# Attention on one core: 8 of a batch's 48 probability blocks transposed by VectorE in 32x32 tiles, their tiles moved by GpSimd and by DMA

**Profile.** One profiled execution on the slowest core, in us unless ns is written; L12 is line 12 of the kernel. 1 busy time (PEld: TensorE's weight loads), 2 busy tenths in 40 slices (PEclk: granted clock), 3 DMA queues, 4 the chain that ended last, 5 costly groups with the idle time before them and its releaser, 6 DMA issues.

```text
span 2335.2 us, 55151 instructions
## 1 busy us (share of the span) xinstructions
PE 2305.9 (99%) x19258; PEld 2120.7 (91%) x19258; DVE 1811.3 (78%) x4502; ACT 1510.3 (65%) x3431; POOL 996.6 (43%) x1055
## 2 busy tenths in 40 slices
PE   9999999999999999998999999999999999999998
PEld 7888888888888888887999999999999999999998
DVE  6777787777777887777778778687787786877867
ACT  5889999888899998887434444444444444444443
POOL 3222333123223322230446555555574655655655
PEclk9999999999999999999999999999999999999999
DMA  7456656655566566563313021121120211202101
GB/s 202 105 143 157 168 150 151 150 135 128 139 159 168 148 152 152 135 151 91 109 28 85 9 63 49 33 58 37 39 73 8 77 37 30 83 12 59 53 15 34
DMA packets 228145, 220.41 MB, mean 94 GB/s; under 512 B 122912, under 2 KB 168480, under 8 KB 227872
## 3 DMA queue, kind: packets, MB, share of 16 engines
q1 hardware_dynamic: 226272, 215.64, 36.6%
q10 hardware_dynamic: 1600, 1.25, 0.3%
HBM read 78.39 MB, written 25.17 MB: 44 GB/s over the span
## 4 chain that ended last, share of the span: by engine, by line
PE 48%; DVE 3%; issue 1%; DMA 0%; POOL 0%; DVEq 0%; SPq 0%; POOLq 0%
PE b_ps_rows L1266 13%; PE b_ps_mixed L1266 12%; PE b_ps_mixed L1298 12%; PE ps_scores_or_u L39 8%; PE b_ps_t L1242 1%; PE b_ps_t L1279 1%; PE ps_scores_or_u L1256 1%; DVE x_or_mixed L1544 1%; DVE z_or_y L1579 1%; DVE b_bn_m L1551 1%; DMA z_or_y<-in_L_gnn_Wr_dram 0%; DVE h_lo L1473 0%; DVE h_lo L1469 0%; DVE b_mv_m L1556 0%; PE b_ps_mixed L1228 0%
## 5 line engine op out<-in xcount | busy, mean ns | idle before, releaser
L683 ACT ACTIVATE probs_or_u<-probs_or_u,a_neg_max 128x512 f32<-128x512 f32 x768 | 554.6, 724 | 54.4 <-DVE a_neg_max L851 41.4
L522 PE MATMUL a_ps_probs_t<-ident,probs_or_u 128*128 128x128 f32 x3072 | 461.9, 273 | 3.7 <-ACT a_probs_t L676 2.0
L522 PEld LDWEIGHTS a_ps_probs_t<-ident,probs_or_u 128*128 128x128 f32 x3072 | 370.1, 140 | 87.0 <-issue 16.6
L676 ACT ACTIVATE a_probs_t<-a_ps_probs_t 128x512 f32<-128x512 f32 x592 | 351.1, 593 | 66.2 <-PE a_ps_probs_t L522 65.9
L1171 POOL TENSOR_TENSOR b_rows<-b_full,b_rows 128x384 fp32r<-128x384 f32 x256 | 267.8, 1049 | 229.1 <-ACT b_rows L1365 229.1
L1365 ACT ACTIVATE b_rows<-b_full 128x384 fp32r<-128x384 f32 x256 | 134.2, 524 | 325.1 <-DVE b_full L1520 324.6
L511 PE MATMUL ps_scores_or_u<-a_stack 128*128 128x512 f32 x764 | 335.1, 439 | 1.4 <-DVE a_neg_max L851 1.2
L851 DVE CUSTOM_DVE_ANT_0 probs_or_u<-ps_scores_or_u,neg_adj_or_x 128x512 f32<-128x512 f32 x384 | 261.2, 686 | 90.9 <-PE ps_scores_or_u L511 79.6
L851 DVE CUSTOM_DVE_ANT_0 probs_or_u<-ps_scores_or_u,a_neg_adj_odd 128x512 f32<-128x512 f32 x384 | 261.0, 686 | 81.9 <-PE ps_scores_or_u L511 80.2
L410 POOL TENSOR_TENSOR x_or_mixed<-x_or_mixed,x_res_or_z 128x384 f32<-128x384 f32 x60 | 61.0, 1017 | 452.5 <-DVE x_or_mixed L800 452.5
L1298 PE MATMUL b_ps_mixed<-b_rows,b_at 128*128 128x384 f32 x1152 | 241.8, 340 | 0.0
(11 more groups left out here) (170 smaller groups left out, 5932.7 us busy)
## 6 DMA issues: line engine op xcount, KB each, us to landing
a_stack<-qk_or_adj SPq DMA_DIRECT2D x752, 128.0 KB, 2.6
adj_or_delta<-in_adj_dram SPq DMA_DIRECT2D x16, 1024.0 KB, 9.5
qk_or_adj<-in_adj_dram SPq DMA_DIRECT2D x16, 1024.0 KB, 5.5
x_res_or_z<-in_x_dram SPq DMA_DIRECT2D x16, 768.0 KB, 5.3
x_dram<-x_or_mixed SPq DMA_DIRECT2D x64, 192.0 KB, 2.5
probs_or_u<-adj_or_delta SPq DMA_DIRECT2D x384, 32.0 KB, 2.0
out_dram<-z_or_y SPq DMA_DIRECT2D x64, 192.0 KB, 2.2
x_or_own<-in_x_dram SPq DMA_DIRECT2D x15, 768.0 KB, 6.7
```

Source lines behind the costliest of these rows:

```text
L522: last = nc.tensor.transpose(ps_probs_t[u % 2][:, cols(k)], probs[:, u % 4, cols(k)], ident[:, :])
L676: act.activation(probs_t[:, u % RING, :, :], ps_probs_t[u % 2][:, :].rearrange("p (k q) -> p k q", k=R), ACT.Copy).then_inc(pt_by_act, 1)
L683: act.activation(probs[:, n % 4, :], probs[:, n % 4, :], ACT.Exp, scale=-1.0, bias=neg_max[:, n:n + 1], accum_out=row_sum[:, par, r, h:h + ...
```

**Old kernel.**

- median of 3 runs: 2337.28 us (2337.05 to 2337.42)
- profiled execution, its span: 2337.03 us, 2335.2 us
- PE busy: 2305.9 us (99%)
- DVE busy: 1811.3 us (78%)
- ACT busy: 1510.3 us (65%)
- POOL busy: 996.6 us (43%)
- DVE idle before L851, over the 16 batches: 90.9 + 81.9 us, nearly all until PE's scores

**Computes.**

```python
# x: (16, 512, 384), adj: (16, 512, 512); 12 heads of 32
h = relu(layernorm(x))
q, k, v = split_heads(h @ Wq + bq), split_heads(h @ Wk + bk), split_heads(h @ Wv + bv)
scores = einsum('bhqd,bhkd->bhqk', q, k) / sqrt(32) + beta * adj[:, None]
scores = where(adj[:, None] > 0, scores, -9e15)
probs = softmax(scores, axis=-1)
x = x + merge_heads(einsum('bhqk,bhkd->bhqd', probs, v))
h = relu(layernorm(x))
x = x + two_layer_graph_convolution(h, adj, ...)      # untouched by the change
```

**Change tried.** The units 16, 17, 24, 25, 32, 33, 40 and 41 of a batch are no longer transposed by TensorE nor copied out of PSUM. VectorE transposes each within its 32x32 tiles into `turned` (space of the output tile `x1_sb`, two units at a time), and the 16 moves of 32-partition stripes that put the tiles of a pair in their places are split: 8 copies by GpSimd, 8 DMAs of 32 KB by SyncE. TensorE waits for both ahead of the groups concerned, and takes the products with the values at the end of their step. The load of the next adjacency goes to the end of SyncE's list for a batch, GpSimd's work on it is cut in three between the copies, and the step tables are set anew.

```diff
+        HOP_UNITS = [16, 17, 24, 25, 32, 33, 40, 41]
+        HOP_LAG = 3
+        HB = 32
+        TURNS = [(i, (i + d) % HG) for d in (0, 1, 2, 3) for i in range(HG)]
+        MOVES, HOPS = TURNS[:8], TURNS[8:]
...
-        QK_STEPS = {1: [0, 1, 2, 3, 4, 5], 2: [6, 7, 8, 9, 13, 14], 0: [20, 21, 26, 29, 31, 34]}
+        QK_STEPS = {1: [0, 1, 2, 3, 4, 5], 2: [6, 9, 10, 11, 12, 13], 0: [21, 22, 24, 28, 31, 33]}
...
@@ SyncE
+            def hop_pair(b, k):
+                u = HOP_UNITS[2 * k]
+                sp.wait_ge(blocked, (b * PAIRS + k) * 2 + 2)
+                sp.sem_inc(settled_sp, 1)
+                sp.wait_ge(pv_mm, b * G * R + u // HG - 2)
+                for b_in, b_out in HOPS:
+                    sp.dma_start(probs_t_blocks(u, cols(b_out, HB), b_in),
+                                 turned_blocks(cols(b_in, HB), b_out)).then_inc(hopped, 16)
...
-                if nxt:
-                    sp.wait_ge(neg_ready, b + 1)
-                    sp.sem_inc(settled_sp, 1)
-                    sp.dma_start(adj_raw[:, :, :], adj_v[c]).then_inc(adj_in, 16)
                 if cur:
                     if prev:
                         sp.wait_ge(scores_mm, b * UN)
                         sp.sem_inc(settled_sp, 1)
                     stack_group(b, par, 2)
...
+                if cur:
+                    hop_pair(b, 0)
+                    hop_pair(b, 1)
                 if nxt and c < NB - 1:
                     sp.wait_ge(z_ready, c * R + R)
                     sp.dma_start(x_norm[:, :, :], x_v[c + 1]).then_inc(x_in, 16)
+                if cur:
+                    hop_pair(b, 2)
                 if nxt:
                     sp.wait_ge(scores_mm, b * UN + R * HG)
                     sp.sem_inc(settled_sp, 1)
                     stack_group(c, 1 - par, 0)
+                if cur:
+                    hop_pair(b, PAIRS - 1)
+                if nxt and c < NB - 1:
+                    sp.wait_ge(neg_ready, c + 1)
+                    sp.sem_inc(settled_sp, 1)
+                    sp.dma_start(adj_raw[:, :, :], adj_v[c + 1]).then_inc(adj_in, 16)
...
@@ GpSimd: move_pair
+                for n, (b_in, b_out) in enumerate(MOVES):
+                    pool.wait_ge(moved, (b * PAIRS + k) * len(MOVES) + n)
+                    pool.tensor_copy(probs_t_blocks(u, cols(b_out, HB), b_in),
+                                     turned_blocks(cols(b_in, HB), b_out)).then_inc(moved, 1)
...
@@ TensorE
-                    if (u >= 0 and cur) or (u < 0 and prev):
+                    if not by_hop(u) and ((u >= 0 and cur) or (u < 0 and prev)):
...
+                            if by_hop(HG * g):
+                                pe.wait_ge(moved, (b * PAIRS + pairs_hopped(HG * g + HG - 1)) * len(MOVES))
+                                pe.wait_ge(hopped, (b * PAIRS + pairs_hopped(HG * g + HG - 1)) * len(HOPS) * 16)
...
@@ VectorE
+                    u = n - HOP_LAG
+                    if cur and u >= 0 and by_hop(u):
+                        k, half = divmod(HOP_UNITS.index(u), 2)
+                        if half == 0:
+                            if k == 0:
+                                dve.wait_ge(x1_free, b * R * 16 + R * 16)
+                            dve.wait_ge(moved, (b * PAIRS + k) * len(MOVES))
+                            dve.wait_ge(hopped, (b * PAIRS + k) * len(HOPS) * 16)
+                        dve.wait_ge(exp_done, b * UN + u + 1)
+                        nc.vector.transpose(turned[:, half, :], probs[:, u % 4, :]).then_inc(blocked, 1)
```

More of the change, by code:

```diff
@@ L186, in attention_phase, with by_hop, units_hopped, pairs_hopped @@
         masks_made = sem("a_masks_made")
+        blocked, moved, hopped = sem("a_blocked"), sem("a_moved"), sem("a_hopped")
         wt_mm, wt_hi, wt_lo = sem("a_wt_mm"), sem("a_wt_hi"), sem("a_wt_lo")
-        DVE_UNITS = [2, 11, 14, 17, 20, 22, 28, 29, 35, 41, 46]
+        DVE_UNITS = [1, 6, 12, 14, 19, 22, 28, 30, 35, 38, 47]
+        HOP_UNITS = [16, 17, 24, 25, 32, 33, 40, 41]
+        PAIRS = len(HOP_UNITS) // 2
+        APART = HOP_UNITS[1] - HOP_UNITS[0]
+        HOP_LAG = 3
+        HB = 32
+        TURNS = [(i, (i + d) % HG) for d in (0, 1, 2, 3) for i in range(HG)]
+        MOVES, HOPS = TURNS[:8], TURNS[8:]
         def by_dve(u):
             return u % UN in DVE_UNITS
+        def by_hop(u):
+            return u % UN in HOP_UNITS
+        def units_hopped(u):
+            return sum(v <= u for v in HOP_UNITS) - sum(v - UN > u for v in HOP_UNITS)
+        def pairs_hopped(u):
+            return units_hopped(u) // 2
+        def transposed(u):
+            return u + 1 - units_hopped(u)
         def dve_moved(u):
@@ L200, in act_moved, with same_bank_before, bank_of_transposes, turned_blocks @@
         def act_moved(u):
-            return u + 1 - dve_moved(u)
-        ACT_MOVES, DVE_MOVES = act_moved(UN - 1), dve_moved(UN - 1)
+            return transposed(u) - dve_moved(u)
+        ACT_MOVES, DVE_MOVES, TRANSPOSED = act_moved(UN - 1), dve_moved(UN - 1), transposed(UN - 1)
+        def same_bank_before(u):
+            return [v for v in range(u - 6, u) if not by_hop(v)][-2]
+        def bank_of_transposes(u):
+            return (transposed(u) - 1) % 2
+        turned = x1_sb[:, :, :].rearrange("p r d -> p (r d)")[:, 0:2 * N].rearrange("p (u n) -> p u n", u=2)
+        def turned_blocks(parts, block):
+            return turned[parts, :, :].rearrange("p u (k q) -> p u k q", k=R)[:, :, :, cols(block, HB)]
+        def probs_t_blocks(u, parts, block):
+            return probs_t[parts, u % RING:u % RING + APART + 1:APART, :, cols(block, HB)]
         def unit(u):
@@ L209, in attention_phase @@
         PER_HEAD = 16 * len(STACKED)
-        QK_STEPS = {1: [0, 1, 2, 3, 4, 5], 2: [6, 7, 8, 9, 13, 14], 0: [20, 21, 26, 29, 31, 34]}
-        OUT_STEPS = [5, 6, 7, 8]
-        STATS_STEPS, AGGR_STEPS = [0, 2, 5, 8], [4, 8, 9, 9]
-        Z_STEPS = [11, 12, 12, 13]
+        QK_STEPS = {1: [0, 1, 2, 3, 4, 5], 2: [6, 9, 10, 11, 12, 13], 0: [21, 22, 24, 28, 31, 33]}
+        OUT_STEPS = [5, 6, 8, 9]
+        STATS_STEPS, AGGR_STEPS = [0, 0, 0, 0], [3, 10, 10, 10]
+        Z_STEPS = [12, 13, 14, 14]
         HT_STEPS = [17, 18, 19]
-        V_STEPS = [22, 23, 24, 33, 34, 36, 38, 39, 41, 42, 44, 46]
+        V_STEPS = [22, 25, 27, 30, 34, 36, 38, 39, 41, 42, 44, 46]
         WARM_UP = [22, 6]
@@ L336, in _ @@
             stack_first_heads(sp, 0)
+            sp.wait_ge(neg_ready, 1)
+            sp.dma_start(adj_raw[:, :, :], adj_v[1]).then_inc(adj_in, 16)
             walk(sp, body)
@@ L393, in prepare, with scale_adj @@
                                    ).then_inc(neg_steps, 1)
+            def scale_adj(c):
+                pool.wait_ge(moved, ((c - 1) * PAIRS + 1) * len(MOVES))
                 pool.wait_ge(neg_steps, c * 2 + 1)
@@ L397, in prepare, with join_adj @@
                                    ALU.mult, ALU.add).then_inc(neg_steps, 1)
+            def join_adj(c, par):
+                pool.wait_ge(moved, ((c - 1) * PAIRS + 2) * len(MOVES))
                 pool.wait_ge(neg_steps, c * 2 + 2)
@@ L400, in prepare, with move_pair @@
                                    ).then_inc(neg_ready, 1)
+            def move_pair(b, k, nxt):
+                u = HOP_UNITS[2 * k]
+                pool.wait_ge(blocked, (b * PAIRS + k) * 2 + 2)
+                pool.sem_inc(settled_pool, 1)
+                pool.wait_ge(pv_mm, b * G * R + u // HG - 2)
+                pool.sem_inc(settled_pool, 1)
+                if k == 0 and nxt:
+                    pool.wait_ge(neg_steps, (b + 1) * 2 + 1)
+                elif k == 0:
+                    pool.wait_ge(rstd_ready, NB + 1)
+                elif k == 1 and nxt:
+                    pool.wait_ge(neg_steps, (b + 1) * 2 + 2)
+                elif k == 2 and nxt:
+                    pool.wait_ge(neg_ready, b + 2)
+                for n, (b_in, b_out) in enumerate(MOVES):
+                    pool.wait_ge(moved, (b * PAIRS + k) * len(MOVES) + n)
+                    pool.tensor_copy(probs_t_blocks(u, cols(b_out, HB), b_in),
+                                     turned_blocks(cols(b_in, HB), b_out)).then_inc(moved, 1)
             def body(b, par, prev, cur, nxt):
@@ L415, in body @@
                     inverse_deviation(NB)
+                for k in range(PAIRS) if cur else ():
+                    move_pair(b, k, nxt)
+                    if nxt and k == 0:
+                        scale_adj(b + 1)
+                    elif nxt and k == 1:
+                        join_adj(b + 1, 1 - par)
             prepare(0, 0, True)
@@ L513, in body @@
                     u = n - T_LAG
-                    if (u >= 0 and cur) or (u < 0 and prev):
+                    if not by_hop(u) and ((u >= 0 and cur) or (u < 0 and prev)):
                         pe.wait_ge(exp_done, b * UN + u + 1)
-                        if u >= 2 or prev:
-                            if by_dve(u - 2):
```

(52 more changed lines are left out.)

**Forecast.** TensorE, busy 99% of the span, was taken to bound attention. A batch gains 3.2 us and loses about 11, over some 15 batches about +115 us: 2450 us, between 2350 and 2515.

**Outcome.** Slower: a run takes 9.8% more time than it did.

The changed kernel took 2568.04 us (median of 4 runs, 2563.70 to 2571.21) against 2337.35 us before, a ratio of 1.0983 with a 95% interval of 1.0964 to 1.1002. The profiled execution took 2571.21 us, its span is 2569.2 us against 2335.2 us: 234.0 us more.

A forecast was written before the change was run, and what follows sets the result against it.

The forecast's parts named there:

- the time freed: TensorE in attention: eight units fewer to transpose free 2.8 to 3.5 us a batch, about 50 us in 16 batches.
- the slow clock after the waits: TensorE's products behind late stripes: the forecast counted waits as idle time only and gave slower work no time.
- the stripes do not fit into SyncE's list: SyncE's list in attention: stripes stand behind stack groups and land late; a batch loses about 11 us.
- its clockwork: SyncE issues a DMA every 0.6 to 0.8 us whatever its size; eight stripes take 5.5 us, landing some 2 us later.
- How the waits spread: TensorE ahead of the products: first pair stalls about 5 us, last about 7 us, the pairs between just fit.
- VectorE's 5.6 us of transposes a batch: VectorE in attention: eight transposes of 0.70 us fit into the 10.8 us a batch it idles ahead of the scores.
- a stall delays the queue's next work: SyncE's queue: each stall also delays the work queued next; no separate size was given.

**Why the prediction was wrong.**

The main cause of the outcome is the eight DMAs of 32 KB for each pair of units (the stripes), which stand behind other DMAs in SyncE's list and land after TensorE wants them; TensorE pays for it by the wait and, after long waits, by a slow clock. With the stripes and the waits for them left out, the kernel took 2325.91 us, 242.1 us less than with the change (2568.04 us). With the same DMAs, and only the first pair's stripes put in the middle of a stack group (16 DMAs that rearrange queries and keys) instead of behind it, it took 2478.09 us. Of the 245.1 us between the spans with and without stripes (2569.2 and 2324.1 us), 181.7 us are idle time of TensorE, and 63.4 us are the same 18746 matmuls taking longer, 2339.0 instead of 2275.6 us. SyncE's list is not the only path that is too late: with all 16 moves of a pair made GpSimd copies and no stripe left, the kernel took 2415.84 us, still above the 2336.44 us before, and 84.6 us of TensorE's idle time ended with a copy.

The forecast said slower, 2450 us between 2350 and 2515; it was 2568.04 us. The way was right; two terms of the sum failed, the time freed (50 us, measured 10.5) and the slow clock after the waits, which was put at nothing (measured up to 63 us). Point by point:

- **That the stripes do not fit into SyncE's list** was right, and so was its clockwork: in the batch followed, the stripes were issued right behind the stack group, 0.65 to 0.69 us each, 5.2 to 5.5 us a pair, and the product came 1.5 to 1.7 us later. About 11 us of waiting a batch were forecast, some 165 us over 15 batches; the waits that a stripe ended measured 168.7 us.
- **How the waits spread** was not right, and that their sum came so near was in part luck. The first pair was to wait about 5 us, the last about 7, those between not at all. Summed over the 16 batches TensorE waited 82.6 us for the first pair (5.2 us each), 47.6 us for the last (3.0 us each) and 39.8 us for the two between. In one batch the product of the last pair could start 17.5 us after the stack group ahead of its stripes, where 19 were reckoned, and TensorE wanted it 14.2 us after, where 11.5 were reckoned. The forecast's own 5 and 7 us also make 12, not the 11 that it went on with, and it gave a stack group 11.4 us whose row has 12.63.
- **The freed time was mis-sized.** The forecast took 50 us off for the eight units that TensorE no longer transposes. Without the stripes, where nothing else hides the gain, it was 10.5 us: TensorE's busy time fell by 30.3 us, and its idle time rose by 19.2 us. Its waits ahead of the scores rose from 1.4 to 16.2 us, and 13.7 us of them end with VectorE's minimum, where before it was 1.2 us. So VectorE's 5.6 us of transposes a batch did fit into its idle time on average, but not at every step; that is read from the rows and was not tried by itself, and why the busy time fell by no more than 30.3 us stays open.
- **A term was missing: the clock of TensorE after the waits.** The forecast took a wait for idle time only. In one batch of the trace TensorE waits 5.19 us, the granted clock of the stretch of 4 us in which it starts again is 0.63 on average, between its two levels of 2.4 GHz (1.00) and 1.2 GHz (0.50), and the product takes 3.31 us instead of 1.96. All products together took 233.2 us with the change and 187.7 us without the stripes; all matmuls took 63.4 us longer. That this is the clock was tried: with TensorE kept at work on idle transposes through the two long waits of a batch, its mean granted clock was 0.997 instead of 0.968, the other matmuls took 56.6 us less, and the kernel took 2533.55 us, 34.5 us less, though the stripes came no sooner (the first pair's were issued on average 8.7 us after the product ahead of them began, with the change 8.6 us). The Trainium skill, "TensorE: Matmul & The Clock Gate", section "HAM oscillation — how this bites in real kernels", describes this pattern: a TensorE that waits for a DMA between bursts is set back to its slow clock and begins each next burst slowly. The trace agrees for the longest waits: all 16 products of first pairs, behind waits of 4.2 to 6.0 us, took 3.2 to 3.6 us instead of 1.96. It does not agree for every wait: of the products of last pairs, all of which waited, 11 of 16 were slow.

The miss in numbers, by the spans: 234.0 us were lost, about 115 forecast. TensorE's idle time with the stripes was 182 us more than without them, where 165 us of waits were forecast, the gain 11 instead of 50 us, the matmuls' longer time 63 us instead of none: 182 + 63 - 11 = 234 us. Of the 182 us, 168.7 are waits for stripes, and 10.4 are waits for stack transfers, which the kernel without stripes does not have: the forecast had said that a stall delays the queue's next work, but gave it no price.

The Trainium skill, "DMA: Bandwidth & Descriptors", section "Issuing engines are not separate DMA queues", says that issuing from several engines only saves the sequencer's time to initiate a DMA, "which is usually small relative to the DMA itself". For these stripes of 32 KB the trace shows that it is not small: the median is 0.61 us to issue one and 2.0 us from issue to landing, and eight in a row take on average 5.2 to 5.5 us to issue, by pair. No run here issued them from another engine.

**What to carry to other kernels.**

Work taken off a full engine is worth what the path that replaces it leaves over: before a DMA is put into such a path, write down the issuing engine's list with start times, since a small DMA costs its issue time and the whole list ahead of it, and compare the landing with the time at which the waiting engine wants it. A wait of TensorE is to be priced with the slow work after it, not as idle time alone. In this kernel, moving one pair's stripes up SyncE's list gave back more (90 us) than filling two waits a batch with idle matmuls (34.5 us). The time taken off a full engine is only an upper bound of the gain: of 50 us reckoned, 10.5 us were left even without the stripes, in part because TensorE then waited more for other engines.

**What the runs showed of the hardware.**

The length of a wait alone does not tell whether the clock falls. In the trace of the change one product (L685) behind a wait of 3.15 us took 1.96 us, at a granted clock of 1.00. With the first pair's stripes put in the middle of the stack group, one (L686) behind a wait of 2.08 us took 3.53 us, at a granted clock of 0.53 on average, so mostly at 1.2 GHz. In the 4 us ahead of them TensorE had been busy 0.85 us in the first case and 1.92 us in the second:

```profile
109.85 1.96 PE L685 MATMUL a_ps_ctx<-a_probs_t,a_v 128*32 128x128 f32 x64 [3.15 <-DMA a_probs_t<-x_or_mixed]
```

```profile
456.92 3.53 PE L686 MATMUL a_ps_ctx<-a_probs_t,a_v 128*32 128x128 f32 x64 [2.08 <-DMA a_probs_t<-x_or_mixed]
```

GpSimd's copies of 32 partitions x 256 elements took much the same time in every run: 396 to 397 ns on average with eight a pair beside the stripes, 394 ns with eight and no stripes, 396 ns with sixteen a pair.
